# Row statistics of three of seven groups moved from ScalarE to VectorE inside the first sort, key turns placed anew

## The edit

The sums and squared deviations of groups 0, 1 and 2 (21 blocks) are no longer made by ScalarE. VectorE makes them with its batch-norm statistics operations, one group each ahead of sort steps 13, 17 and 21. The reciprocal moves from behind step 62 of the sort to behind step 42. TensorE's three transposes of keys move from blocks 38, 42 and 46 to block 40, block 46 and behind the last block.

```diff
-TURN_AT_BLOCK = (38, 42, 46)
+TURN_AT_BLOCK = (40, 46)
-NORM_STEP = 62
+NORM_STEP = 42
+STAT_GROUPS = 3
+STAT_STEPS = (12, 16, 20)
...
+        stat = STAT_GROUPS * TBLK
+        first_bn = oh_flat[:, 0:6 * stat].rearrange("p (j c) -> p j c", j=stat)
+        first_mv = oh_flat[:, 6 * stat:8 * stat].rearrange("p (j c) -> p j c", j=stat)
...
-            act.wait_ge(s_x[0], 16)
-            total(0)
-            for g in range(TGRP):
+            for g in range(STAT_GROUPS, TGRP):
                 act.wait_ge(s_x[g], 32 if g == TGRP - 1 else 16)
-                for t in range(max(g * TBLK, 1), (g + 1) * TBLK):
+                for t in range(g * TBLK, (g + 1) * TBLK):
                     total(t)
-            act.wait_ge(sums_done, BLOCKS)
-            act.mul(nmean[:, :], sums[:, :], -1.0 / D).then_inc(act_step, 1)
+            act.wait_ge(sums_done, BLOCKS - stat)
+            act.mul(nmean[:, stat:BLOCKS], sums[:, stat:BLOCKS], -1.0 / D).then_inc(act_step, 1)
             act.wait_ge(act_step, 1)
-            with act.Fori(0, TGRP) as g:
+            with act.Fori(STAT_GROUPS, TGRP) as g:
...
-            act.wait_ge(ssq_done, BLOCKS)
+            act.wait_ge(ssq_done, BLOCKS - stat)
+            act.wait_ge(stats_ready, STAT_GROUPS)
...
+            def block_stats(g):
+                own = slice(g * TBLK, (g + 1) * TBLK)
+                dve.wait_ge(s_x[g], 16)
+                for t in range(g * TBLK, (g + 1) * TBLK):
+                    last = v.bn_stats(first_bn[:, t, :], rows[:, t, 0:D])
+                last.then_inc(stat_step, 1)
+                dve.wait_ge(stat_step, 2 * g + 1)
+                for t in range(g * TBLK, (g + 1) * TBLK):
+                    last = v.bn_aggr(first_mv[:, t, :], first_bn[:, t, :])
+                last.then_inc(stat_step, 1)
+                dve.wait_ge(stat_step, 2 * g + 2)
+                v.tensor_scalar(ssq[:, own], first_mv[:, own, 1], float(D), None, ALU.mult)
+                v.tensor_scalar(nmean[:, own], first_mv[:, own, 0], -1.0, None, ALU.mult).then_inc(stats_ready, 1)
+
             sort = sorted_list(0)
             for n_step, asked in enumerate(sort):
+                if n_step in STAT_STEPS:
+                    block_stats(STAT_STEPS.index(n_step))
                 if n_step == NORM_STEP:
...
-            with pe.Fori(TURN_AT_BLOCK[1] // 2, TURN_AT_BLOCK[2] // 2) as i:
-                two_blocks(i)
-            turn_key(2, 3)
-            with pe.Fori(TURN_AT_BLOCK[2] // 2, BLOCKS // 2) as i:
+            with pe.Fori(TURN_AT_BLOCK[1] // 2, BLOCKS // 2) as i:
                 two_blocks(i)
             multiply_xn(BLOCKS - 1, 0)
+            turn_key(2, 3)
             pe.wait_ge(xw_made, BLOCKS)
```

More of the change, by code:

```diff
@@ L246, in gnn_moe @@
         sums_done, ssq_done, std_done = sem("sums_done"), sem("ssq_done"), sem("std_done")
+        stat_step, stats_ready = sem("stat_step"), sem("stats_ready")
         rstd_ready, xn_done = sem("rstd_ready"), sem("xn_done")
```

## What the kernel has to compute

```python
x      # (6250, 256) f32;  src, dst: 106250 edges
def layernorm(x): m, v = mean(x), var(x); return (x - m) / sqrt(v + 1e-5)

X = layernorm(x)                                   # <- its mean and variance are what the change moves
deg = segment_sum(1, src);  denom = max(deg, 1)
neigh_mean = segment_sum(X[dst], src) / denom
H = relu(X @ W_root + neigh_mean @ W_neigh + b)
x = x + tanh(segment_sum(abs(H[src] - H[dst])**2, src) / denom)
t = layernorm(x)
x = x + t + sum over the top 2 of 8 experts of share * (gelu(t @ w1[e] + b1[e]) @ w2[e] + b2[e])
```

## The kernel as it stood

| | |
|---|---|
| time, median of 3 | 2860.44 us |
| the profiled execution | 2866.17 us, span 2864.4 us |
| granted TensorE clock over the span | 0.872 |
| busy: PE, DVE, POOL, ACT | 74%, 75%, 66%, 25% |
| VectorE ends sort step 42, step 62 | 44.5 us, 60.17 us |
| waits of VectorE in 60 to 170 us: for the root, for the totals of counts, for the first key turn | 8.6, 8.4, 13.7 us |
| VectorE ends the steps ahead of the first key turn | 111.3 us |
| starts of the three key turns on TensorE | 135.87, 143.40, 150.18 us |
| last product copied by ScalarE | 154.3 us |
| sorted list ready; first gather starts | 159.0; 160.19 us |
| mean time from one gather to the next in the passes | 1.25 us |
| gathers issued in 160-360, 360-560, 560-760, 760-960 us | 155, 157, 159, 160 |
| granted clock in the same four stretches | 0.71, 0.78, 0.80, 0.88 |

### One profiled run, no edit

One profiled execution on the slowest core, in us unless ns is written; L12 is line 12 of the kernel. 1 busy time (PEld: TensorE's weight loads), 2 busy tenths in 40 slices (PEclk: granted clock), 3 DMA queues, 4 the chain that ended last, 5 costly groups with the idle time before them and its releaser, 6 DMA issues.

```text
span 2864.4 us, 44214 instructions
## 1 busy us (share of the span) xinstructions
PE 2128.3 (74%) x6238; PEld 1048.7 (37%) x6239; DVE 2160.5 (75%) x5759; ACT 722.5 (25%) x2068; POOL 1887.7 (66%) x1922
## 2 busy tenths in 40 slices
PE   0767777767777777749999999999999933578780
PEld 0533333333444444312222222222222223366660
DVE  7678887776777777688888888888888888854455
ACT  8811111000000000033333333333333345122220
POOL 0167777777777777757777777777777733067770
PEclk9977777778888889769999999999999955589995
DMA  3133333363333333353333333333333343123338
GB/s 111 64 105 102 102 102 102 105 165 105 105 104 105 105 104 105 104 161 104 104 104 104 104 104 104 104 104 104 105 105 104 105 133 107 36 80 100 101 100 285
DMA packets 159744, 312.10 MB, mean 109 GB/s; under 512 B 36870, under 2 KB 99273, under 8 KB 159689
## 3 DMA queue, kind: packets, MB, share of 16 engines
q0 software_dynamic: 90240, 246.54, 29.4%
q1 hardware_dynamic: 69449, 65.01, 7.0%
HBM read 271.58 MB, written 39.84 MB: 109 GB/s over the span
## 4 chain that ended last, share of the span: by engine, by line
POOL 32%; DMA 23%; issue 18%; PE 9%; DVE 6%; ACT 3%; ACTq 2%; DVEq 1%; POOLq 1%; SPq 0%
POOL ring L465 31%; DMA ring<-h_rows,stage 9%; DMA ring<-xw_rows,stage 9%; PE ps L1441 5%; DMA ring<-x_rows,stage 4%; PE ps L1558 2%; ACTq L639 2%; ACT stage L633 1%; DMA ring<-pick_rows 1%; PE ps L1547 1%; DVE ring L1144 1%; DVE rows L1356 1%; DVE big L1189 1%; ACT ring L652 0%; PE ps L1567 0%
## 5 line engine op out<-in xcount | busy, mean ns | idle before, releaser
L1441 PE MATMUL ps<-ring,onehot 128*128 x3712 | 1680.4, 568 | 400.5 <-ACTq L654 217.5
L987 DVE TENSOR_TENSOR rows<-rows,ps 128x257 f32 (+1 forms) x1856 | 1028.7, 554 | 452.4 <-PE ps L1441 428.0
L1441 PEld LDWEIGHTS ps<-ring,onehot 128*128 128x128 f32 x3712 | 675.2, 212 | 1393.1 <-issue 1361.7
L465 POOL DMA_INDIRECT ring<-xw_rows,stage x832 | 801.8, 964 | 263.4 <-issue 225.6
L465 POOL DMA_INDIRECT ring<-h_rows,stage x832 | 790.7, 950 | 258.6 <-issue 228.4
L974 DVE TENSOR_SCALAR onehot<-iota_row,erow,nblk 128x128 f32<-128x128 f32 x1888 | 689.9, 367 | 3.2 <-issue 2.0
L652 ACT ACTIVATE ring<-ring 128x256 f32<-128x256 f32 x832 | 346.3, 416 | 661.2 <-DMA ring<-h_rows,stage 661.1
L633 ACT COPY stage<-idx_i 128x8 int32 (+1 forms) x208 | 40.8, 197 | 925.2 <-DMA ring<-xw_rows,stage 520.3
L513 POOL DMA_INDIRECT ring<-x_rows,stage x108 | 108.7, 1007 | 100.5 <-ACT stage L769 76.7
L855 DVE TENSOR_TENSOR big<-big 128x256 f32<-128x256 f32 x448 | 169.7, 420 | 3.8
L531 POOL DMA_INDIRECT pick_rows<-ring,stage x108 | 107.9, 999 | 35.5 <-issue 31.4
(11 more groups left out here) (190 smaller groups left out, 1316.6 us busy)
## 6 DMA issues: line engine op xcount, KB each, us to landing
ring<-xw_rows,stage POOLq DMA_INDIRECT x832, 2.7
ring<-h_rows,stage POOLq DMA_INDIRECT x832, 2.7
ring<-pick_rows SPq DMA_DIRECT2D x14, 896.0 KB, 8.7
xw_rows<-rows SPq DMA_DIRECT2D x7, 896.0 KB, 4.1
h_rows<-rows SPq DMA_DIRECT2D x7, 896.0 KB, 4.2
x_rows<-ring SPq DMA_DIRECT2D x7, 896.0 KB, 4.1
rows<-in_x SPq DMA_DIRECT2D x6, 896.0 KB, 10.9
ring<-h_rows SPq DMA_DIRECT2D x6, 896.0 KB, 6.7
```

The costliest lines, as they stand in the source:

```text
L465: pool.indirect_dma_start(ring[:, (slot + 1) % TURN, 0:D], None, table, bass.IndirectOffsetOnAxis(ap=stage[:, h, c:c + 1], axis=0))\
L987: v.tensor_tensor(row, row, bank[(GROUP * h + c) % ACC_BUFS][:, 0:width], ALU.add).then_inc(added, 1)
L1441: mm(bank[s % ACC_BUFS][:, 0:width], onehot[:, h, c, :], ring[:, ds(chunks[c] % TURN, 1), 0:width].rearrange("p a d -> p (a d)"), start=Tr ...
```

## Forecast, written ahead of the run

The prediction took the first sort on VectorE, which releases the first gather, to bound the front. With the list ready at 149.3 instead of 159.0 us and the rest shifting along, it forecast 9.6 us less, 2850.8 us, range 2846.5 to 2856.0.

## Timing with the edit

Run time stayed within half a per cent, down by 0.2%.

| | before | after |
|---|---|---|
| time, median (13 runs each, side by side) | 2860.7 us | 2855.8 us (2851.54 to 2864.05) |
| ratio, 95% interval | | 0.998 [0.9972, 0.9988] |
| profiled execution, its span | 2866.17, 2864.4 us | 2864.05, 2862.3 us |
| starts of the key turns on TensorE | 135.87, 143.40, 150.18 | 124.69, 133.50, 140.23 |
| first gather of the first pass | 160.19 | 150.71 |

The kernel is 4.9 us faster at the median (0.17%; 5.8 us by the means). The first gather starts 9.5 us earlier.

What follows compares the result with a forecast made beforehand.

Steps and rivals of the forecast that it cites:

- the outcome that was given a chance of 0.09: Whole kernel: its time stays within 0.2% of the kernel before; chance 0.09.
- the one given 0.88: Whole kernel: it gets faster by over 0.2%; chance 0.88.
- What bounds the front: the first sort on VectorE releases the first gather.: First 160 us: the sort of list 0 ends last, and its list releases the first gather at 160.19.
- VectorE gains three groups of statistics at 3.5 us each and comes last to the reciprocal, at 54.9 us.: Front: VectorE gains 10.4 us of work, reaches the reciprocal without a wait and starts the products 13.9 us earlier.
- The first key turn at 124.7, the second 8.9 us later, the third 6.8 us after that, the list at 149.3 us.: TensorE's key turns: the first moves from 135.87 to 124.7; the list is ready at 149.3 instead of 159.0.
- An earlier first gather shifts the rest of the program as a whole.: From the first gather on: GpSimd issues gathers nearly without a gap, so the whole 9.6 us is kept, giving 2850.8.
- The way to slower: a low TensorE clock for longer at the start of the passes.: Before the first gathers: TensorE idles longer, its clock stays low; twice the earlier loss costs 11.3 us, 2862 us; slower 0.03.
- the nine gathers missing in 160 to 760 us: In 160 to 760 us before the change: GpSimd issued about 9 gathers of 1.25 us fewer than its full rate.

Runs made afterwards that it cites:

- the late start: The changed kernel with 24 more VectorE operations of 0.39 us, results unread, behind the first sort's last step: 2861.12 us, 1.0004 of the kernel before.

## Looking back

### Why the prediction was right in its direction and twice too large in its size

The measured outcome, 4.9 us less where 9.6 were forecast, has two parts. The change starts the first gather 9.5 us earlier, and it moves VectorE's later loops 48 instructions on in its code, which costs about 4 us (1 to 6 by the interval) in stages that it doesn't edit. The number that shows the first part: with VectorE's later code moved to a third place, 64 instructions further on, and the first gather at 150.47 us, the changed kernel took 2850.8 us against 2861.0 us for the kernel before beside it, ratio 0.9969 [0.9959, 0.998]: 8.9 us less by the ratio, 5.7 to 11.7 by its interval, for a first gather 9.7 us earlier. The number that shows the second part: the kernel before, with 48 empty instructions in a spot where VectorE idles and the first gather unmoved, took 2864.95 us against 2860.97 us for the kernel before beside it, ratio 1.0013 [1.0004, 1.0022]. That kernel and the changed one have VectorE's loops in the same places; their times, 2864.95 and 2855.8 us, differ by 9.15 us, and their first gathers, at 159.86 and 150.71 us, by 9.15 too (an agreement closer than the times' scatter of 1 to 2 us would warrant, and they were not run side by side).

That 2855.8 us fell into the stated range of 2846.5 to 2856.0 is luck: it lies 0.2 us under the upper end, and no term of the forecast stood for the cost that brought it there. By the medians the gain is 0.17%, which is in the outcome that was given a chance of 0.09 and not in the one given 0.88; by the ratio, 0.998, it stands at the border of the two.

Point by point:

- *What bounds the front: the first sort on VectorE releases the first gather.* Right. The list was ready at 149.5 us and the first gather started at 150.71. With the front's gain taken back by 24 more VectorE operations behind that sort the kernel took 2861.1 us, where the kernel before took 2860.7; but this edit moved the later code too, by 24 instructions more, and so is no clean measure.
- *VectorE gains three groups of statistics at 3.5 us each and comes last to the reciprocal, at 54.9 us.* Right, and a little dear: a group took 3.2 us (20.55 to 23.73), and the reciprocal started at 53.58 us without a wait.
- *The first key turn at 124.7, the second 8.9 us later, the third 6.8 us after that, the list at 149.3 us.* Measured: 124.69, 133.50, 140.23 and 149.5 us. The front was forecast as 9.6 us shorter and was 9.5 shorter. That the first of them agrees to 0.01 us is luck: the reciprocal came 15.2 us earlier and not 13.9, and the 40 blocks up to the turn took 1.3 us longer than in the forecast (from block 30 on ScalarE began a pair of blocks every 2.93 us, where it was every 2.76 before).
- *An earlier first gather shifts the rest of the program as a whole.* This is the step that failed. As a statement about waits it holds: GpSimd paces the passes, and with VectorE's later code at the third place the changed kernel kept the lead. What it left out, as a term put at nothing, is that the 48 added instructions shift the code as well as the time at which it starts. In the loop that orders the picks (which rows go to which expert; a loop of 72 VectorE instructions) a late turn went from 5.93 to 6.14 us through that alone, 1.4 us in all between the second pass and the experts; it returned to 5.92 us with the code moved on, and went to 6.14 us in the kernel before with its code moved by the same 48. The other 2 to 3 us of the 4 are measured as a total only, and where they are lost stays open. One run doesn't fit a fixed cost: with the 24 operations more behind the first sort, so with the code 72 instructions from its old place and the first gather at 160.41 us, the loop was interrupted all the same and lost its 1.4 us, but the whole took 0.4 us more than the kernel before (1.4 less to 3.7 more by the interval). What lies beyond the loop's 1.4 us therefore depends on the place, or is smaller than 4.0 makes it.
- *The way to slower: a low TensorE clock for longer at the start of the passes.* It did not come. In 160 to 360 us the mean granted clock was 0.75 where it had been 0.71, and GpSimd issued 155 gathers as before. Its reading was wrong too: it charged the nine gathers missing in 160 to 760 us to the clock, and a good part of them was held up by the second sort. With that sort's exchange steps left out, the kernel before issued 159, 161 and 158 gathers in the three stretches where it had issued 155, 157 and 159, at a granted clock of 0.80, 0.79 and 0.80 where it had been 0.71, 0.78 and 0.80: in the second stretch four gathers came back at nearly the same clock, while in the first both changed.

A rival that looked good in the traces was the second sort, whose steps hold up gathers that start under them: the first 384 gathers lost 12.8 us before and 15.9 after (each gather's distance to the next over 1.253 us, summed). With that sort's steps out of both kernels they still differed by 5.6 us where their starts differ by 10.4, so it does not explain the loss.

That an interruption sits at a fixed place in the code, about instruction 4260, fits the Trainium skill's page "Runtime: NRT & Kernel Launch", section "Instruction fetch mechanics": instructions come in blocks of 256, two of them held at a time for VectorE. The traces agree on the distance: in the changed kernel without the second sort the same loop begins at instruction 3934 and is interrupted behind its thirteenth matmul, 3934 + 13 x 5 = 3999, about 256 ahead of 4255. On the cost they differ from it. That page of the Trainium skill calls the cost of crossing such a block's boundary mostly hidden. Here a short loop across one loses about 0.1 us at that place and 0.1 at its return, in each of its late turns, and nothing in its first ones; the measurement decides. That fetching code is what takes this time is not shown: no run here measured the fetch itself.

### What to carry to other kernels

An edit moves two things: the time at which later work starts, and the place of all later code on the same engine; in this kernel of some 4500 VectorE instructions with short loops the second was worth 0.13% to the worse (0.04 to 0.22) and, moved on, about 0.1% back. When a gain in one stage fades in stages that weren't touched, compare the turns of each loop in the two traces, late ones with late ones, and before you judge a change of this size, time it once more with empty instructions added in a spot where the engine idles. A control that adds or removes instructions of the engine in question, as the late start here did, changes that second thing too.

### What the runs showed of the hardware

- 48 empty VectorE instructions, executed while VectorE waited, cost 4.0 us of 2861 (ratio 1.0013 [1.0004, 1.0022]); 64 more in the changed kernel brought the ratio to the kernel before from 0.998 to 0.9969. The loop that shows it was interrupted after 10 pairs of operations with its code at 4205, after 6 at 4229, after 13 at 3934, and not at all at 3886, 4157 or 4269. An interrupted late turn took 6.14 us for 5.92; the first turns, at 5.32 us, were not interrupted at any place.
- VectorE does not pace the first pass, and yet the second sort cost the kernel 13.8 us, 11 of them in that pass by the two traces: with the exchange steps out, the kernel before took 2846.88 us. A gather that starts under such a step (two inputs and the output in SBUF) takes longer: of the first 384, the 113 that started under a sort operation or up to 0.2 us ahead of one took 1.04 us in the mean, the other 271 0.95. Of the kernel before, VectorE and GpSimd around 209 us:

```profile
206.42 0.95 POOL L465 DMA_INDIRECT ring<-xw_rows,stage  x1 [0.31 <-issue]
...
209.01 0.75 DVE L855 TENSOR_TENSOR big<-big 128x256 f32<-128x256 f32 x2
209.04 1.21 POOL L465 DMA_INDIRECT ring<-xw_rows,stage  x1 [0.30 <-issue]
```

1.21 us where the gather at 206.42 took 0.95. The Trainium skill's page "GPSIMD Engine Reference", section "Specifications", says that GpSimd's SBUF interfaces are shared with VectorE and contended by VectorE instructions with two SBUF inputs; the trace agrees, with 0.26 us for this gather and 0.09 in the mean.
